# First rows of two stages loaded ahead of their barriers, mask work cut at the last chunk, and two pieces of GpSimd's work moved to VectorE

### What does this kernel compute?

```python
# layer 0, experts (2 of 8)
h1 = gelu(einsum('btd,nde->btne', x, W1) + b1)
output = sum((einsum('btne,nef->btnf', h1, W2) + b2) * routing_mask[..., None], axis=-2)
# layer 1: x2 -> scan over chunks of the sequence -> x3
# layer 1, experts (1 of 16): rows go to the expert of their largest logit
y = relu(x @ W1[e] + b1[e]) @ W2[e] + b2[e]
out = x3 + gate * y
```

### What was edited?

- Mix: the masks of the chunk past the last are no longer sent to memory and spread (their computing stays). The DMA queue's last batch is written out after the loop. The 8 activation tiles become 4, each used twice, and the two tiles of results x2 become one. The freed room holds scan's first chunk, which is loaded as the last transfer of mix.
- Scan: the first chunk is there; at its end it loads the first chunk of route into a kept tile.
- Route: the first chunk is there; of the eight pieces of the lower part of the first expert's weights the last four are cut by VectorE after its last chunk.
- Expert: for the last expert VectorE does the bias, the gate and the residual in two halves, and GpSimd only issues the four scatters, two after each half.

```diff
@@ mix
-        act_e = [sb(f"act{e}", [F0, T]) for e in range(E0)]
+        act_e = [sb(f"act{e}", [F0, T]) for e in range(E0 // 2)] * 2
-        x2 = [sb(f"x2{h}", [P, SUB, D]) for h in range(2)]
+        x2 = sb("x2", [P, SUB, D])
@@ mix, DMA queue
-                        spread_masks(i + 1, (c + 1) % 2)
+                        if c < CPB - 1 or not last:
+                            spread_masks(i + 1, (c + 1) % 2)
                         wait_alone(sp, x2_done, i + 1, always)
-                        sp.dma_start(d["x2"][ds(i * T, T), :].rearrange("(s p) f -> p s f", p=P), x2[c % 2][:, :, :]).then_inc(x2_stored[c % 2], 16)
+                        sp.dma_start(d["x2"][ds(i * T, T), :].rearrange("(s p) f -> p s f", p=P), x2[:, :, :]).then_inc(x2_stored, 16)
+                with loop(nc, sp, 0, B - 1) as b:
+                    batch(b, False)
+                batch(B - 1, True)
+                sp.dma_start(keep["sc_xin0"][:, :, :], d["x2"][0:T, :].rearrange("(s p) f -> p s f", p=P)).then_inc(scan_in, 16)
+                sp.wait_ge(x2_stored, 16 * NCH)
...
+                sp.wait_ge(scan_in, 16)
@@ mix, VectorE
-                        dve.wait_ge(x2_stored[h], 16 * (b * 2 + c // 2))
+                        dve.wait_ge(x2_stored, 16 * i)
@@ scan
-        xin = [sb(f"xin{h}", [P, SUB, D]) for h in range(4)]
+        xin = [keep["sc_xin0"]] + [sb(f"xin{h}", [P, SUB, D]) for h in range(1, 4)]
-                load(0, 0)
+                sp.sem_inc(x_in[0], 16)
...
+                sp.dma_start(keep["ro_xin0"][:, :, :], d["x3"][0:T, :].rearrange("(s p) f -> p s f", p=P)).then_inc(route_in, 16)
+                sp.wait_ge(route_in, 16)
@@ route
-        xin = [sb(f"xin{c}", [P, SUB, D]) for c in range(CPB)]
+        xin = [keep["ro_xin0"]] + [sb(f"xin{c}", [P, SUB, D]) for c in range(1, CPB)]
-                load(0, 0)
+                sp.sem_inc(x_in[0], 16)
@@ route, GpSimd
-                        if last:
+                        if last and 2 * c < PIECES // 2:
                             for j in range(2 * c, 2 * c + 2):
                                 pool.wait_ge(ex_upper, j + 1)
                                 lower_part(nc.gpsimd, piece(first_c[1], j), piece(first_w, j), piece(first_c[0], j))
@@ route, VectorE, at the end of the batch
+                    if last:
+                        for j in range(PIECES // 2, PIECES):
+                            dve.wait_ge(ex_upper, j + 1)
+                            lower_part(nc.vector, piece(first_c[1], j), piece(first_w, j), piece(first_c[0], j))
@@ expert, GpSimd
-                for h in range(2):
-                    results(E1 - 2 + h, PAIRS - 1, h)
+                results(E1 - 2, PAIRS - 1, 0)
+                for s in range(CS):
+                    pool.wait_ge(ready, s // 2 + 1)
+                    move(1, s)
@@ expert, VectorE
-                sums(E1 - 1, PAIRS - 1, 1)
+                dve.wait_ge(y_done, E1)
+                dve.wait_ge(b_in[1], 32 * PAIRS)
+                dve.wait_ge(rest_in[1], 16 * PAIRS)
+                dve.wait_ge(stored[1], 16 * CS * (PAIRS - 1))
+                for k in range(2):
+                    rows = y[1][:, 2 * k:2 * k + 2, :]
+                    nc.vector.tensor_tensor(rows, ps_y[1][k][:, :, :], b2[1][:, :].unsqueeze(1).to_broadcast([P, 2, D]), ALU.add)
+                    dve.drain()
+                    nc.vector.tensor_tensor(rows, rows, rest[1][:, 2 * k:2 * k + 2, D:2 * D], ALU.mult)
+                    dve.drain()
+                    nc.vector.tensor_tensor(rows, rows, rest[1][:, 2 * k:2 * k + 2, 0:D], ALU.add).then_inc(ready, 1)
```

More of the change, by code:

```diff
@@ L1014, in mix_phase @@
         x2_done, half_done, w2g_done, gate_set, one_set = sem("x2_done"), sem("half_done"), sem("w2g_done"), sem("gate_set"), sem("one_set")
-        x2_stored = [sem(f"x2_stored{h}") for h in range(2)]
+        x2_stored, scan_in = sem("x2_stored"), sem("scan_in")
         with nc.Block() as block:
@@ L1034, in spread_masks @@
                     for k in range(E0 // 2):
-                        if not isinstance(n, int):
+                        if not (isinstance(n, int) and n == 0):
                             wait_alone(sp, weighed, (n - 1) * E0 + 2 * k + 2, always)
@@ L1049, in _, with batch @@
                 spread_masks(0, 0)
-                with loop(nc, sp, 0, B) as b:
+                def batch(b, last):
                     for c in range(CPB):
@@ L1057, in _ @@
                         load_o((b + (c + 2) // CPB) % B, (c + 2) % CPB, c % 2)
-                        spread_masks(i + 1, (c + 1) % 2)
+                        if c < CPB - 1 or not last:
+                            spread_masks(i + 1, (c + 1) % 2)
                         wait_alone(sp, x2_done, i + 1, always)
-                        sp.dma_start(d["x2"][ds(i * T, T), :].rearrange("(s p) f -> p s f", p=P), x2[c % 2][:, :, :]).then_inc(x2_stored[c % 2], 16)
+                        sp.dma_start(d["x2"][ds(i * T, T), :].rearrange("(s p) f -> p s f", p=P), x2[:, :, :]).then_inc(x2_stored, 16)
[4 more added lines that the diff above has]
+                sp.wait_ge(x2_stored, 16 * NCH)
                 for h in range(2):
-                    sp.wait_ge(x2_stored[h], 16 * NCH // 2)
                     sp.wait_ge(x_in[h], 16 * ((NCH + 3 - h + 1) // 2))
@@ L1065, in _ @@
                 for k in range(E0 // 2):
-                    sp.wait_ge(spread_in[k], 16 * (NCH + 1))
+                    sp.wait_ge(spread_in[k], 16 * NCH)
+                sp.wait_ge(scan_in, 16)
             @block.gpsimd
@@ L1269, in _ @@
                         dve.wait_ge(sums_done, i + 1)
-                        dve.wait_ge(x2_stored[h], 16 * (b * 2 + c // 2))
+                        dve.wait_ge(x2_stored, 16 * i)
                         for k in range(2):
-                            last = nc.vector.tensor_tensor(x2[h][:, 2 * k:2 * k + 2, :], ps_f[k][:, :, :], x1[h][:, 2 * k:2 * k + 2, :], ALU.add)
+                            last = nc.vector.tensor_tensor(x2[:, 2 * k:2 * k + 2, :], ps_f[k][:, :, :], x1[h][:, 2 * k:2 * k + 2, :], ALU.add)
                         last.then_inc(x2_done, 1)
@@ L1506, in scan_phase @@
         cT_in = [sem(f"cT_in{h}") for h in range(2)]
-        a_done, a_out = sem("a_done"), sem("a_out")
+        a_done, a_out, route_in = sem("a_done"), sem("a_out"), sem("route_in")
         v1_done, v2_done, v3_done, uh_done = sem("v1_done"), sem("v2_done"), sem("v3_done"), sem("uh_done")
@@ L2491, in expert_phase @@
         upper_done, w_cut = sem("upper_done"), sem("w_cut")
-        h_done, hid_done, hid_cut, y_done, y_out = sem("h_done"), sem("hid_done"), sem("hid_cut"), sem("y_done"), sem("y_out")
+        h_done, hid_done, hid_cut, y_done, y_out, ready = sem("h_done"), sem("hid_done"), sem("hid_cut"), sem("y_done"), sem("y_out"), sem("ready")
         PAIRS = E1 // 2
@@ L2553, in _, with move @@
             def _(pool):
+                def move(h, s):
+                    nc.gpsimd.indirect_dma_start(d["x3"], bass.IndirectOffsetOnAxis(ap=rest[h][:, s, 2 * D:ROW - D].bitcast(U32), axis=0),
+                                                 y[h][:, s, :], None, bounds_check=N - 1, oob_is_err=False).then_inc(stored[h], 16)
                 def results(e, m, h):
@@ L2562, in results @@
                     for s in range(CS):
-                        nc.gpsimd.indirect_dma_start(d["x3"], bass.IndirectOffsetOnAxis(ap=rest[h][:, s, 2 * D:ROW - D].bitcast(U32), axis=0),
-                                                     y[h][:, s, :], None, bounds_check=N - 1, oob_is_err=False).then_inc(stored[h], 16)
+                        move(h, s)
                 def lower_weights(e, h, j):
@@ L2740, in hold @@
                 keep[n] = stack.enter_context(nc.sbuf_tensor(n, shape, dt))
-        hold(whole, ident=([P, P], F32))
+        hold(whole, ident=([P, P], F32), ro_xin0=([P, SUB, D], F32))
         hold(whole, ro_wg=([P, KD, E1], F32), ro_bg=([P, E1], F32), ro_iota=([P, E1], F32), upper=([P, P], F32), ones=([P, P], F32),
@@ L2746, in program @@
              sc_dtb=([P, NH], F32), sc_a_neg=([P, NH], F32), sc_dvec=([P, NH], F32), sc_conv_w=([P, CTL, TAPS], F32), sc_conv_b=([P, CTL], F32),
-             sc_nw=([P, KD], F32), sc_nb=([P, KD], F32), sc_rms=([P, DI // P], F32), sc_mhalf=([P, 16], F32))
+             sc_nw=([P, KD], F32), sc_nb=([P, KD], F32), sc_rms=([P, DI // P], F32), sc_xin0=([P, SUB, D], F32), sc_mhalf=([P, 16], F32))
         hold(until_mix, mi_w1c0=([P, E0, KD, F0], F32R), mi_w1c1=([P, E0, KD, F0], F32R), mi_gvec=([P, 4, B + 1, D], F32), mi_b1=([F0, E0], F32),
```

### What did one profiled run look like?

One profiled execution on the slowest core, in us unless ns is written; L12 is line 12 of the kernel. 1 busy time (PEld: TensorE's weight loads), 2 busy tenths in 40 slices (PEclk: granted clock), 3 DMA queues, 4 the chain that ended last, 5 costly groups with the idle time before them and its releaser, 6 DMA issues. The chain is left out here.

```text
span 5038.0 us, 108786 instructions
## 1 busy us (share of the span) xinstructions
PE 4661.5 (93%) x35325; PEld 2561.6 (51%) x35325; DVE 4141.8 (82%) x6451; ACT 3503.2 (70%) x6777; POOL 1374.1 (27%) x1290
## 2 busy tenths in 40 slices
PE   8689999999999999999999879999699999965998
PEld 6533333333333333333333357777466666655887
DVE  6689999999999999999999856666577877775554
ACT  3358888888888888888888723333477877744554
POOL 1321111111111111111111133333234344445776
PEclk9879999999999999999999989999799999956999
DMA  8941222222222122212222123232100000044552
GB/s 264 297 113 39 44 52 44 45 43 46 55 44 44 35 53 53 44 39 44 52 44 48 31 87 106 88 116 89 39 29 20 29 20 22 27 160 151 167 165 95
DMA packets 247818, 375.78 MB, mean 75 GB/s; under 512 B 61567, under 2 KB 172690, under 8 KB 238732
## 3 DMA queue, kind: packets, MB, share of 16 engines
q1 hardware_dynamic: 231440, 312.27, 24.7%
q0 software_dynamic: 15904, 57.38, 3.1%
HBM read 241.16 MB, written 136.46 MB: 75 GB/s over the span
## 5 line engine op out<-in xcount | busy, mean ns | idle before, releaser
L833 DVE TENSOR_REDUCE at_mxp<-at_ps_m 128x2 f32<-128x1024 f32 x2092 | 2526.2, 1222 | 78.5 <-PE at_ps_m L886 52.5
L764 ACT ACTIVATE at_prob<-at_ps_s 128x512 f32<-128x512 f32 x4100 | 2227.4, 596 | 331.7 <-PE at_ps_s L876 300.5
L896 PE MATMUL at_ps_o<-at_prob,at_vs 128*32 128x256 f32 x16384 | 1313.9, 393 | 14.0 <-ACT at_osum L770 14.0
L876 PE MATMUL at_ps_s<-at_qs,at_ks 51*128 51x512 f32 x4100 | 1038.0, 501 | 4.7 <-DMA at_qs<-t_largest 4.2
L886 PE MATMUL at_ps_m<-at_ks,at_qs 49*128 49x512 f32 x4184 | 858.4, 406 | 49.7 <-DMA at_ks<-t_alibi 36.5
L876 PEld LDWEIGHTS at_ps_s<-at_qs,at_ks 51*128 51x128 f32 x4100 | 385.1, 184 | 854.2 <-ACT at_prob L764 849.1
L896 PEld LDWEIGHTS at_ps_o<-at_prob,at_vs 128*32 128x32 f32 x16384 | 324.4, 108 | 776.8 <-issue 389.8
L556 POOL TENSOR_TENSOR at_total<-at_total,at_minus 128x16 f32<-128x16 f32 x65 | 190.4, 2929 | 1132.6 <-DMA at_total<-at_osum 1132.6
L886 PEld LDWEIGHTS at_ps_m<-at_ks,at_qs 49*128 49x128 f32 x4184 | 404.6, 190 | 71.6 <-DMA at_ks<-t_alibi 36.9
L1297 ACT ACTIVATE mi_act<-mi_ps_h,mi_b 128x512 f32<-128x512 f32 x131 | 89.9, 686 | 351.4 <-PE mi_ps_h L1385 350.9
L68 DVE TENSOR_TENSOR ex_hidc<-ex_hid,ex_hidc 128x512 fp32r<-128x512 f32 x128 | 154.8, 1219 | 161.6 <-ACT ex_hid L2643 161.6
(11 more groups left out here) (322 smaller groups left out, 6403.6 us busy)
## 6 DMA issues: line engine op xcount, KB each, us to landing
mi_spread<-t_masks SPq DMA_DIRECT2D x68, 512.0 KB, 4.9
t_parts<-pr_parts SPq DMA_DIRECT2D x64, 512.0 KB, 6.8
at_ks<-t_parts SPq DMA_DIRECT2D x102, 256.0 KB
t_buf<-at_blank POOLq DMA_DIRECT2D x64, 384.5 KB, 3.3
at_qs<-t_parts SPq DMA_DIRECT2D x96, 256.0 KB
at_vs<-t_v SPq DMA_DIRECT2D x17, 1024.0 KB
ex_rest<-t_buf SPq DMA_DIRECT2D x16, 1026.0 KB, 5.3
t_v<-pr_vaug SPq DMA_DIRECT2D x64, 256.0 KB, 5.8
```

Source lines behind the costliest of these rows:

```text
L764: nc.scalar.activation(prob[0 if up is None else (t + 1) % 2][:, j, :], ps_s[bank][:, :], ACT.Exp).then_inc(s_read, 1)
L833: nc.vector.tensor_reduce(out[:, s4, k + i, 2 * pair:2 * pair + 2], ps_m[i][:, :, :], AX.X, ALU.max).then_inc(mx_read, 1)
L876: nc.tensor.matmul(ps_s[bank][:, :], ks[s][a:a + QROWS, j // 2, t1 * P:(t1 + 1) * P], qs[s][a:a + QROWS, j // 2, c * T:(c + 1) * T], start ...
L896: last = nc.tensor.matmul(ps_o[32 * j:32 * j + 32, q0:q1], vs[s][:, t, 32 * j:32 * j + 32], prob[t % 2][:, j, q0:q1], start=(t == 0 and ha ...
```

### What were the times without the change?

| | |
|---|---|
| median of 3 runs | 5026.35 us (5023.26 to 5029.09) |
| the profiled execution | 5039.53 us, its span 5038.0 us |
| busy share of the span | PE 93%, DVE 82%, ACT 70%, POOL 27% |
| last store of mix issued, first load of scan issued | 3539.16, 3548.98 us |
| last store of scan issued, first load of route issued | 4428.85, 4433.14 us |
| DMA engines' busy share, 3536 to 3540, 3540 to 3542, 3542 to 3544, 3544 to 3546 us | 0.99, 1.00, 0.90, 0.08 |

### What happened to the run time?

Run time stayed within half a per cent, down by 0.39%.

The changed kernel takes 5010.43 us (median of 7 runs, 4999.68 to 5026.26) against 5029.09 us for the kernel before (7 runs, 5023.26 to 5042.05). The ratio is 0.9961 with a 95% interval of 0.9944 to 0.9979, so 19.6 us less (10.6 to 28.2 us, from the ratio times 5029.09). The profiled execution of the change took 4999.68 us, its span is 4998.1 us. It is the fastest of its seven, while the profiled execution of the kernel before, 5039.53 us, lies near the slow end of its own; so the two traces differ by more than the medians do.

What follows compares the result with a forecast made beforehand. TensorE sets the pace inside stages, but the change acts at seams where everything waits for one chain: 1.5 + 4.5 + 2.5 + 2.5 + 4.4 = 15.4 us, from 5026.35 to 5011 us, 8 times in 10 between 5004 and 5020.

Steps and rivals of the forecast that it cites:

- The sum: Whole kernel: 1.5 + 4.5 + 2.5 + 2.5 + 4.4 = 15.4 us less, from 5026.35 to 5011 us.
- Mix to scan: Seam after mix's last store: fewer mask loads save 1.5 us, VectorE's ended wait for first rows 4.5 us.
- Scan to route: Seam before route: VectorE's 3.96 us wait goes, the early load lengthens scan's end by 1.5 us; 2.5 us less.
- End of route: Last batch of route: with GpSimd's last cuts on VectorE, the last scatter is issued 2.5 us sooner; 2.5 us less.
- its risks: Seams and stages: early loads delay barriers, VectorE's work stalls GpSimd's scatters, addresses and fetches cost; 5037 us, slower 0.04.
- The tail: End of program: last expert's work on VectorE in halves, four scatters starting near 5026.2 us; 4.4 us less.

### Why the prediction came true, and which of its steps missed

**The cause.** The kernel got faster because four idle stretches at the ends of stages, where all engines wait for one chain, got shorter: 6.3 us between mix and scan, 2.0 us between scan and route, 1.1 us at the end of route and 3.4 us at the end of the program, 12.8 us together. They are read from eight traces: two of the kernel before, two of the change, and four of kernels with a part of it. In these they repeat within a microsecond, except for mix to scan in the kernels without that part of the change (14.9, 12.4 and 12.9 us). The measured gain is 19.6 us, with 10.6 to 28.2 us as its interval, and 12.8 us lies in it. Timed by halves, the mix part with scan's early load alone gave 10.6 us (3.5 to 18.1) and all the rest alone 4.0 us (-2.0 to 10.1, not clear of no change), 14.6 us together. That the timed gain is larger than the traced one by some 7 us was not shown to be anything but scatter. A rival for it, that the shorter pause keeps TensorE's clock up for the next stage, finds no support: the clock had fallen to 0.50 before scan's first matmul in the change as well, and over the first 40 us of scan it reads 0.71, against 0.72 in the kernel before.

**The sum.** The prediction was 5011 us, which is 15.4 us under a median of 5026.35 us for the kernel before, and the measured median is 5010.43 us. The close hit is in part luck. The kernel before measured 5029.09 us against the change, so the timed gain was 19.6 us, and the four places in the traces give 12.8 us: one is 4.2 us more than the sum, the other 2.6 us less. Of its terms, the one for the end of route was too large by more than half.

**Mix to scan: right.** It said 6.0 us: 1.5 us from taking four mask loads out of the queue and putting one load of rows in, and 4.5 us from VectorE no longer waiting for its first rows. The traces show 6.3 us on the mean, 5.2 to 7.9 us by pairs. The gap between the stages went from 9.8, 7.1 and 7.5 us to 6.4 to 6.6 us, 1.7 us less on the mean, and VectorE's wait of 4.5 to 4.8 us went. With only the masks past the last chunk left out the gap was 4.22 us, and with the early load as well 6.43 us, so the load gives back 2.2 us and saves a wait of 4.9 us. By these traces the masks are worth 3.8 us of the 6.3 us and the early load 2.6 us. That one activation tile now serves two experts and one result tile all chunks cost no wait that the traces show: from mix's first instruction to its last store, less TensorE's busy time, it was 79.2 to 80.1 us in the four traces with both and 78.8 to 80.7 us in the three with neither.

**Scan to route: right in its mechanism, a term under-sized.** It said that the early load would save VectorE's 4.0 us and lengthen the end of scan by 1.5 us. The wait went, but the time from last store to the next stage grew from 4.3 to 4.7 us without the early load to 6.3 to 6.9 us with it, by 2.2 us on the mean of four traces each. The load is issued 0.6 us behind the 512 KB store, and the stage ends only when both have landed. The gain was 2.0 us instead of 2.5.

**End of route: the step that failed.** It said that with the last four of GpSimd's eight cuts of the first expert's weights moved to VectorE the last scatter would be issued 2.5 us sooner, and the stage would end 2.5 us sooner. The scatter came 0.3 us sooner, and the stage ended 1.1 us sooner. GpSimd's cuts were no longer ahead of it (2.44 us between 4602.80 and 4605.24 us before), but 0.9 us of that went into the scatters beside VectorE's cuts, of which two took 1.39 and 1.48 us instead of 0.97, and 1.2 us into a gap of 2.37 us ahead of the last group's first scatter where it had been 1.18 us. The first of these the prediction had named among its risks; the second it had not. With the cuts replaced by plain copies on ScalarE the scatters took 0.97 to 0.99 us and the 0.9 us came back, but the gap stayed at 2.37 us. Behind the last scatter 4.0 us pass in either case until the next stage loads; before, it was 4.78 us with GpSimd's own cuts in it, and that is where the rest of the 1.1 us comes from.

The Trainium skill (SBUF — State Buffer, section "Who interferes with whom") says that a VectorE instruction with two inputs in SBUF contends with a GpSimd instruction that reads there. The stretched scatters (1.39 and 1.48 us beside VectorE's cuts, 0.97 to 0.99 us beside ScalarE's copies) agree. It also reports a probe in which such an operation did not stall DMAs; here the issue of an indirect DMA grew by 0.4 to 0.5 us, and the measurement decides.

**The tail: right in its mechanism, a term over-sized.** It said 4.4 us less, with the last expert's bias, gate and residual on VectorE in halves and the first scatter 2.7 us after VectorE's first sum. The three operations on half the rows took 2.23 us as forecast, but the first scatter started 0.8 us behind them, at 3.03 us, and took 1.42 us beside VectorE's second half, where the first scatter took 1.01 us before. From the start of the last scatter to the end it was 3.8 us, against 3.5 us before. The gain was 3.4 us, the same in four traces.

**What the two first traces alone would have taught wrongly.** They differ by 39.9 us, 15.5 us of it inside scan and 9.8 us ahead of mix, where no instruction was changed. The kernel before, run again unchanged, had a scan of 852.0 us, shorter than any of the change's, and a total of 4992.21 us. With equal counts of matmuls the stretch minus TensorE's busy time is 38.2 to 39.1 us in all eight traces, so the difference is TensorE's own busy time, which moves with the granted clock of the execution (0.94 in the 874.7 us, 0.97 in the 852.0 us). The Trainium skill (TensorE: Matmul & The Clock Gate, section "What's actually happening") gives two levels, 1.2 and 2.4 GHz. The trace agrees in its ends: late in the pause between mix and scan the clock reads 0.50, and in many stretches of 40 us inside scan 1.00. By the page no third level stands behind the values between, such as 0.91 and 0.96, so they are means over both. What makes the share of the two differ from one execution to the next was not found.

### What carries over to other kernels?

Where all engines meet at a barrier, a load for the next stage belongs ahead of the barrier, but count its landing behind the last store against it: here it saved 4 to 5 us of waiting and gave some 2.2 us back. Work for an iteration that never comes (the masks past the last chunk) stands in front of the last store, where nothing hides its transfers: with those masks left out the gap behind that store was 4.2 us, with them 7.1 to 9.8 us. Before work is moved to an engine that is free, look at what it will run beside: here 0.9 of the 2.4 us taken from GpSimd went into its scatters. When the gain is 0.4% and executions of one kernel spread over 40 us, read the gain from stretches of the trace without matmuls, and profile each kernel more than once before anything is said of a stretch full of them.

### What was not expected of the hardware?

- One kernel's executions spread from 4998.2 us (mean granted clock 0.952) to 5039.67 us (0.945), and the kernel before from 4992.21 us (0.953) to 5042.05 us.
- A VectorE operation with two inputs in SBUF beside GpSimd's indirect scatters lengthened their issue from 0.97 us to 1.39 and 1.48 us at the end of route and from 1.01 to 1.42 us in the tail; copies on ScalarE did not.
- In route's last batch 2.37 us passed between GpSimd's small sum of targets and its next scatter where the sum follows directly on a scatter (four traces), and 1.18 us where it follows on cuts or on a wait. In the earlier batches, where another small operation stands ahead of the sum, it was mostly 1.2 us, with single values from 0.98 to 2.44 us. VectorE's cuts have no part in it; what else it is stays open, as no experiment took it apart.
